# One product of 65 columns in place of two for attention's values, and a VectorE reduction that sums its halves

## The chip, the cores and the metric

The program runs on one core of one Trainium2 chip. The metric is the device time of one execution in microseconds (us), median of several; lower is better. A core has five engines with queues of their own: TensorE (PE, with its weight loads, PEld), VectorE (DVE), ScalarE (ACT), GpSimd (POOL) and SyncE (SP, which here only issues DMA transfers). SBUF is the memory that all of them compute from; PSUM is the memory that TensorE writes its products to.

## What is computed

A cross-attention layer and a routed feed-forward layer, each with a layer norm ahead and a residual behind, over 32 batches of 128 rows and 1024 features. Cut to what matters:

```
h = layernorm(x)
Q = h @ Wq + bq          # 32 heads of 32
K, V = ctx @ Wk + bk, ctx @ Wv + bv    # 8 kv heads of 32, each for 4 query heads
y = softmax(Q K^T / sqrt(32)) V
x = x + y @ Wo + bo
h = layernorm(x)
top_w = softmax of the 16 largest of (h @ Wr^T) @ keys^T     # 64 experts
x = x + 2 * ((h @ A^T) gated by top_w, 8 columns an expert) @ B^T
```

Everything is float32. The kernel keeps that accuracy on TensorE by splitting an operand into a high part (rounded to 16 bits) and a low part (what the rounding left), and multiplying high by high, high by low and low by high.

## The kernel before

**Tiles, iterations and slots.** A tile is one batch of 128 rows. The program is a pipeline over tiles: iteration i works on five tiles at once, each in another stage: `n` (first norm, tile i+1), `a` (queries, keys, values, tile i), `b` (attention, tile i−1), `c` (output projection Wo and second norm, tile i−2), `d` (feed-forward, tile i−3). Iterations −1 to 3 and 31 to 34 are written out, those between run as a loop. Each engine has its own instruction stream, written by hand in the order in which it is to run; semaphores order the engines among each other.

**TensorE's order.** It sets the frame: 56 steps an iteration, 8 for each of the units KV, A, Q0, W0, W1, B, Q1. KV and the two Q are the projections of stage a (L520, L535), W0 and W1 the halves of the projection with Wo (L520), A and B the feed-forward products (L520). Every 7 steps begin a *slot* g, 0 to 7, one for each kv head: `head_scores` makes the scores of kv head g (L624) at the slot's first step, and `times_values` makes the *value products* four steps later, for the head of two slots back. Three small steps lie between: the router product L608, the single product L591 ("m", it spreads maxima over the partitions, and stands inside W0) and the transposition of the keys (L511, "k", in Q1).

**One kv head's way.** Scores (TensorE) → `head_max` (VectorE L865) → exponentials and `probs_high`, a 16-bit copy (ScalarE L1211, L1216, L1202) → `probs_low` (GpSimd L1375) → `turn_probs`, a transposing DMA that SyncE issues → value products two slots later (TensorE L640 to L642) → `head_out` (VectorE). The value products are, for each of four query heads: high probabilities by high values and a column of ones (33 columns, L640), high probabilities by low values, added onto the first 32 of these (32 columns, L641), low probabilities by high values and ones, added (33 columns, L642). The column of ones gives the softmax's denominator. A row of `v_parts` holds high values (32), a one, low values (32) and a spare column, 66 (`VROW`) in all. The result stands in the PSUM bank `pv`, 33 columns a head, and is overwritten in each slot. `head_out` takes the reciprocal of the denominators out of that bank (L874) and multiplies the 4 × 32 columns by it into `o` (L879; the profile calls `o` wq_space, in whose spare room it lies; so do L535's weights).

**From the heads to W0.** When a tile's 8 heads are in `o`, iteration i+1 of the tile splits it: ScalarE's `out_high` (L1244, `on_h`), VectorE's `out_low` (L887, `on_l`), then SyncE's two transposing DMAs (L414), then W0. The last two heads are multiplied in slots 0 and 1 of that iteration, so head_out of slot 1 is the last that this chain waits for.

**What else stands on the engines there.** VectorE, in order: head_out of slot 1; `value_low` (L943); the maxima of slot 2; `out_low`; head_out of slot 2; `keys_values` (L904, L907, and L914, which multiplies an identity matrix by three maxima into `k_stack`, a product of two tensors in SBUF, and feeds L591); the maxima of slot 3; ... head_out of slot 5; `first_residual`, the statistics of the second norm, the maxima of slot 6. GpSimd, in order: the residual's bias; `probs_low` of slots 1 and 2; the low half of the normed x (L1397, `xn`); `probs_low` of 3 and 4; the low half of the context (L1406, `ctx_l`); `probs_low` of 5. ScalarE: slot 1's exponentials, `value_high` (L1224), `out_high`, slot 2's exponentials; in slot 7 the copy of the transposed keys (L1193).

Of the kernel before, what the change touches and what calls it, by code (L numbers as in the profile page):

```python
# [25 lines left out]
ALU = mybir.AluOpType  # L26
ACT = mybir.ActivationFunctionType
AX_X = mybir.AxisListType.X

P = 128  # L30
# [3 lines left out]
HEADS, KV_HEADS, DH = 32, 8, 32  # L34
GROUP = HEADS // KV_HEADS
# [7 lines left out]
VROW = 2 * DH + 2  # L43
# [57 lines left out]
def xattn_ffn_kernel(nc, x, ctx_t, wq, bq, wkv, bkv, wo, bo, a, b, wr, keys_t, out):  # L101
    with ExitStack() as stack:
        def sb(name, shape, dtype=F32):
            return stack.enter_context(nc.sbuf_tensor(name, shape, dtype))

        def sem(name):
            return stack.enter_context(nc.semaphore(name))
# [60 lines left out]
        v_parts = sb("v_parts", [P, KV_HEADS, VROW], F16)  # L168
# [9 lines left out]
        pt = sb("pt", [P, 2, 2 * GROUP, P], F16)  # L178
# [3 lines left out]
        o = spare[WQ][:, 0:2, :].rearrange("p b n -> p (b n)")  # L182
# [22 lines left out]
        def bank(name):  # L205
            return stack.enter_context(nc.psum_tensor(name, [P, HALF], F32))
# [2 lines left out]
        turn = [bank(f"turn{n}") for n in range(2)]  # L209
        scores = [bank(f"scores{n}") for n in range(2)]  # L210
        pv = bank("pv")
        pv_heads = pv[:, 0:GROUP * (DH + 1)].rearrange("p (h d) -> p h d", h=GROUP)


        ident_zero, ident_done = sem("ident_zero"), sem("ident_done")
# [32 lines left out]
        s_ready, s_maxed, s_biased, exp_done = (sem(n) for n in ("s_ready", "s_maxed", "s_biased", "exp_done"))  # L248
        p_hi, p_lo = sem("p_hi"), sem("p_lo")
        pt_turned = [sem(f"pt_turned{n}") for n in range(2)]  # L250
        pv_ready, sum_inverted, o_done = (sem(n) for n in ("pv_ready", "sum_inverted", "o_done"))

        res_biased = sem("res_biased")
        o_hi, o_lo, ot_turned = (sem(n) for n in ("o_hi", "o_lo", "ot_turned"))
# [37 lines left out]
        def head_behind(on, g):  # L292

            if g >= LATE:
                return (8 * on["b"] + g - LATE, g - LATE) if "b" in on else (None, None)
            return (8 * on["c"] + 8 + g - LATE, 8 + g - LATE) if "c" in on else (None, None)
# [201 lines left out]
        def _(pe):  # L498
# [128 lines left out]
            def times_values(on, g):  # L627

                n, head = head_behind(on, g)
                if n is None:  # L630
                    return
                par = g % 2
                if head == 0:
                    pe.wait_ge(v_hi, on["b"] + 1)
                    pe.wait_ge(v_lo, on["b"] + 1)
                pe.wait_ge(pt_turned[par], pairs_behind(on, g))
                pe.wait_ge(o_done, n)
                for j in range(GROUP):
                    dst = pv_heads[:, j, :]
                    pe.matmul(dst[:, 0:DH + 1], pt[:, par, j, :], v_parts[:, head, 0:DH + 1], start=True, stop=False)  # L640
                    pe.matmul(dst[:, 0:DH], pt[:, par, j, :], v_parts[:, head, DH + 1:2 * DH + 1], start=False, stop=False)  # L641
                    m = pe.matmul(dst[:, 0:DH + 1], pt[:, par, GROUP + j, :], v_parts[:, head, 0:DH + 1], start=False, stop=True)  # L642
                m.then_inc(pv_ready, 1)

# [65 lines left out]
        def _(dve):  # L710
# [156 lines left out]
            def head_out(i, on, g):  # L867

                n, head = head_behind(on, g)
                if n is None:  # L870
                    return
                par = g % 2
                dve.wait_ge(pv_ready, n + 1)
                dve.reciprocal(inv_sum[:, par, :], pv_heads[:, :, DH]).then_inc(sum_inverted, 1)  # L874
                if head == 0 and "c" in on:
                    dve.wait_ge(o_hi, on["c"] + 1)
                    dve.wait_ge(o_lo, on["c"] + 1)
                dve.wait_ge(sum_inverted, n + 1)
                dve.tensor_tensor(o[:, head * P:(head + 1) * P].rearrange("p (h d) -> p h d", h=GROUP), pv_heads[:, :, 0:DH],  # L879
                                  inv_sum[:, par, :].unsqueeze(2).broadcast_to([P, GROUP, DH]), ALU.mult).then_inc(o_done, 1)  # L880


# [566 lines left out]
```

## Time and profile before

| what | value |
|---|---|
| median of 3 runs (lowest to highest) | 1538.48 us (1538.1 to 1540.93) |
| the profiled execution's own time | 1539.96 us |
| its span in the trace | 1538.2 us |
| mean granted TensorE clock, share of full speed | 0.966 |
| busy: TensorE | 1408.2 us, 92% of the span |
| busy: VectorE | 1085.1 us, 71% |
| busy: ScalarE | 954.6 us, 62% |
| busy: GpSimd | 587.5 us, 38% |
| chain that ended last: TensorE | 70% |
| value products L640, L641, L642 | 1024 each |
| reciprocals L874 and multiplications L879 | 256 each |

In the page's 40 slices of 38.5 us TensorE is busy 90% or more in 32 on end, the sixth to the 37th; the loop lies in them. Ahead of them weights are loaded and split. Matmul records overlap each other, since a matmul's own 0.18 to 0.38 us is pipelined: what a product costs is the distance from one start to the next, not its duration.

### The profile page before, as it was taken

What the parts mean: (1) busy time and instruction counts of PE and PEld (TensorE: products, weight loads), DVE (VectorE), ACT (ScalarE), POOL (GpSimd) and SP (SyncE); (2) the same over time, 40 slices, a digit from 0 to 9 for tenths busy, and PEclk for the clock granted to TensorE, in tenths of its full rate; (3) what the DMA queues carried; (4) which work ended last, traced back from release to release, by engine and by line L of the source; (5) the groups of instructions that cost most, each with busy time, mean ns of one, the idle gap of its engine ahead of it and who ended that gap; (6) DMA issues with size and microseconds to landing.
All of it is one profiled execution on the core that took longest, in us unless ns stands there. A gap on an engine that the chain in (4) does not pass through costs nothing.

```text
span 1538.2 us, 43726 instructions
## 1 busy us (share of the span) xinstructions
PE 1408.2 (92%) x15435; PEld 925.1 (60%) x15435; DVE 1085.1 (71%) x2235; ACT 954.6 (62%) x1997; POOL 587.5 (38%) x573
## 2 busy tenths in 40 slices
PE   1646799999999999999999999999999999999767
PEld 0425456666666666666666666666666666666433
DVE  7876467777777777777777777777777777776443
ACT  3356866756666666666676666666666666666520
POOL 1123744434444434434434343434443434442320
PEclk9877999999999999999999999999999999999878
DMA  9434588878777788778877777778887877788641
GB/s 361 174 83 94 112 167 183 189 176 201 185 187 174 172 184 192 177 174 191 202 180 185 175 172 187 181 185 183 191 196 182 184 173 175 185 171 176 140 107 42
DMA packets 575513, 267.23 MB, mean 174 GB/s; under 512 B 511819, under 2 KB 552907, under 8 KB 573676
## 3 DMA queue, kind: packets, MB, share of 16 engines
q1 hardware_dynamic: 575468, 266.64, 74.4%
q8 instruction: 27, 0.44, 0.1%
q14 instruction: 18, 0.15, 0.0%
HBM read 91.17 MB, written 33.55 MB: 81 GB/s over the span
## 4 chain that ended last, share of the span: by engine, by line
PE 70%; DVE 10%; ACT 7%; issue 4%; DMA 4%; SPq 3%; POOL 1%; ACTq 0%; DVEq 0%; POOLq 0%
PE lin L520 43%; PE lin L535 16%; ACT wkv_raw L1216 3%; PE scores L624 3%; DMA pt<-wkv_raw 3%; SPq L414 2%; DVE amax L714 2%; PE pv L640 1%; PE pv L642 1%; PE pv L641 1%; DVE score_max L865 1%; DVE z_l L855 1%; PE turn L511 1%; DMA wkv_raw<-on_l 1%; DVE wq_space L746 1%
## 5 line engine op out<-in xcount | busy, mean ns | idle before, releaser
L1375 POOL TENSOR_TENSOR wkv_raw<-wkv_raw 128x512 f16<-128x512 f32 x256 | 296.7, 1159 | 717.3 <-ACT wkv_raw L1202 717.3
L1216 ACT ACTIVATE wkv_raw<-scores,exp_bias,exp_scale 128x128 f32<-128x128 f32 x1024 | 385.7, 457 | 23.9
L520 PE MATMUL lin<-wo_space,wkv_raw 128*128 128x512 f16 x1536 | 374.2, 384 | 15.2 <-DMA wkv_raw<-on_l 15.0
L535 PE MATMUL lin<-xt_h,wq_space 128*128 128x128 f16 x4096 | 381.0, 221 | 1.3 <-DVE wq_space L746 1.3
L535 PE MATMUL lin<-xt_l,wq_space 128*128 128x128 f16 x2048 | 367.1, 221 | 0.0
L535 PEld LDWEIGHTS lin<-xt_h,wq_space 128*128 128x128 f16 x4096 | 318.1, 99 | 8.3 <-issue 1.4
L1211 ACT ACTIVATE exp_bias<-score_max,exp_minus 128x4 f32<-128x4 f32 x256 | 75.6, 295 | 325.9 <-DVE score_max L865 300.4
L865 DVE TENSOR_REDUCE score_max<-scores 128x4 f32<-128x512 f32 x256 | 175.3, 685 | 112.7 <-PE scores L624 112.1
L520 PEld LDWEIGHTS lin<-wo_space,wkv_raw 128*128 128x128 f16 x1536 | 140.0, 98 | 157.5 <-DMA wkv_raw<-on_l 16.1
L535 PEld LDWEIGHTS lin<-xt_l,wq_space 128*128 128x128 f16 x2048 | 202.6, 99 | 0.0
L520 PE MATMUL lin<-a_space 128*128 128x512 f16 x768 | 188.8, 383 | 3.3 <-DMA a_space<-x_l 2.2
L520 PE MATMUL lin<-b_space 128*128 128x512 f16 x768 | 182.2, 381 | 1.4 <-DVE b_space L851 1.4
L1202 ACT ACTIVATE wkv_raw<-wkv_raw 128x512 f16<-128x512 f32 x256 | 161.4, 630 | 25.7 <-DMA pt<-wkv_raw 2.6
L640 PE MATMUL pv<-v_parts,pt 128*128 128x33 f16 x1024 | 104.8, 179 | 37.0 <-DVE wq_space L879 22.3
L640 PEld LDWEIGHTS pv<-v_parts,pt 128*128 128x128 f16 x1024 | 87.8, 96 | 68.9 <-issue 28.8
L520 PEld LDWEIGHTS lin<-b_space 128*128 128x128 f16 x768 | 71.6, 98 | 79.3 <-issue 1.9
L874 DVE RECIPROCAL inv_sum<-pv 128x4 f32<-128x4 f32 x256 | 45.3, 177 | 101.8 <-PE pv L642 101.8
L520 PEld LDWEIGHTS lin<-a_space 128*128 128x128 f16 x768 | 69.5, 98 | 73.9 <-DMA a_space<-x_l 3.4
L624 PE MATMUL scores<-wkv_raw,qt 96*128 96x128 f16 x1024 | 101.1, 221 | 3.4 <-ACT wkv_raw L1193 1.7
L641 PE MATMUL pv<-v_parts,pt 128*128 128x32 f16 x1024 | 103.8, 178 | 0.0
L642 PE MATMUL pv<-v_parts,pt 128*128 128x33 f16 x1024 | 103.7, 178 | 0.0
L1390 POOL TENSOR_TENSOR wq_space<-wq_space,bo_all 128x1024 f32<-128x1024 f32 x32 | 76.1, 2379 | 64.9 <-DMA wq_space<-x 64.9
(141 smaller groups left out, 2430.9 us busy)
## 6 DMA issues: line engine op xcount, KB each, us to landing
qt<-q_kept SPq DMA_DIRECT2D x192, 128.0 KB, 3.0
x_in<-x SPq DMA_DIRECT2D x32, 512.0 KB, 3.8
ctx_raw<-ctx_t SPq DMA_DIRECT2D x32, 512.0 KB, 3.7
q_kept<-qf SPq DMA_DIRECT2D x64, 256.0 KB, 2.5
wq_space<-x SPq DMA_DIRECT2D x32, 512.0 KB, 3.8
x_kept<-wo_space SPq DMA_DIRECT2D x32, 512.0 KB, 3.4
out<-x_kept SPq DMA_DIRECT2D x32, 512.0 KB, 2.9
wq_space<-wq SPq DMA_DIRECT2D x4, 1024.0 KB, 14.1
```

The costliest lines, as they stand in the source:

```text
L520: m = pe.matmul(lin[b][:, :], lhs[:, k, :], rhs[:, block, :], start=(k == 0 and n == 0), stop=(k == last and n == 2))
L535: m = pe.matmul(dst, w[:, KT * h + n, e * P:(e + 1) * P], t[:, n, :], start=False, stop=(n == KT - 1 and p == 2))
L624: m = pe.matmul(scores[g % 2][:, j * P:(j + 1) * P], qt[:, j, g, :], kt[:, g, :], start=True, stop=True)
L640: pe.matmul(dst[:, 0:DH + 1], pt[:, par, j, :], v_parts[:, head, 0:DH + 1], start=True, stop=False)
L641: pe.matmul(dst[:, 0:DH], pt[:, par, j, :], v_parts[:, head, DH + 1:2 * DH + 1], start=False, stop=False)
L642: m = pe.matmul(dst[:, 0:DH + 1], pt[:, par, GROUP + j, :], v_parts[:, head, 0:DH + 1], start=False, stop=True)
L865: dve.tensor_reduce(score_max[:, par, :], heads, AX_X, ALU.max).then_inc(s_maxed, 1)
L1202: act.activation(p_h[par], probs[:, par, :], ACT.Copy).then_inc(p_hi, 1)
L1211: act.activation(exp_bias[:, g % 2, :], score_max[:, g % 2, :], ACT.Copy, scale=exp_minus[:, 0:1]).then_inc(s_biased, 1)
L1216: e = act.activation(probs[:, g % 2, head], scores[g % 2][:, head], ACT.Exp, bias=exp_bias[:, g % 2, j:j + 1], scale=exp_scale[:, 0:1])
L1375: pool.tensor_tensor(p_l[par], probs[:, par, :], p_h[par], ALU.subtract).then_inc(p_lo, 1)
L1390: pool.tensor_tensor(x_res[:, :], x_res[:, :], bo_all[:, :], ALU.add).then_inc(res_biased, 1)
```

## The change

High probabilities meet high values, ones and low values in one product of 65 columns, so that each query head has 65 columns of `pv` (66 with the spare one) instead of 33; low probabilities by high values and ones stay as they are and are added onto the first 33. The product by low values no longer lands on top of the product by high values, so a VectorE reduction adds column d and column d + 33 of each head into `o`, and the multiplication by the reciprocal works in place there. TensorE's wait for `o_done` of the slot before becomes two, for the reciprocal (`sum_inverted`) and for the reduction (`o_summed`), since both read `pv`.

```diff
-        pv_heads = pv[:, 0:GROUP * (DH + 1)].rearrange("p (h d) -> p h d", h=GROUP)
+        pv_heads = pv[:, 0:GROUP * VROW].rearrange("p (h d) -> p h d", h=GROUP)
...
                 pe.wait_ge(pt_turned[par], pairs_behind(on, g))
-                pe.wait_ge(o_done, n)
+                pe.wait_ge(sum_inverted, n)
+                pe.wait_ge(o_summed, n)
                 for j in range(GROUP):
                     dst = pv_heads[:, j, :]
-                    pe.matmul(dst[:, 0:DH + 1], pt[:, par, j, :], v_parts[:, head, 0:DH + 1], start=True, stop=False)
-                    pe.matmul(dst[:, 0:DH], pt[:, par, j, :], v_parts[:, head, DH + 1:2 * DH + 1], start=False, stop=False)
+                    pe.matmul(dst[:, 0:2 * DH + 1], pt[:, par, j, :], v_parts[:, head, 0:2 * DH + 1], start=True, stop=False)
                     m = pe.matmul(dst[:, 0:DH + 1], pt[:, par, GROUP + j, :], v_parts[:, head, 0:DH + 1], start=False, stop=True)
...
+                o_heads = o[:, head * P:(head + 1) * P].rearrange("p (h d) -> p h d", h=GROUP)
+                both = pv_heads.rearrange("p h (s d) -> p h d s", s=2)[:, :, 0:DH, :]
+                dve.tensor_reduce(o_heads, both, AX_X, ALU.add).then_inc(o_summed, 1)
                 dve.wait_ge(sum_inverted, n + 1)
-                dve.tensor_tensor(o[:, head * P:(head + 1) * P].rearrange("p (h d) -> p h d", h=GROUP), pv_heads[:, :, 0:DH],
+                dve.wait_ge(o_summed, n + 1)
+                dve.tensor_tensor(o_heads, o_heads,
                                   inv_sum[:, par, :].unsqueeze(2).broadcast_to([P, GROUP, DH]), ALU.mult).then_inc(o_done, 1)
```

On TensorE, the first products of a value block in the loop read before:

```order
L535 MATMUL lin<-xt_l,wq_space 128x128
L640 MATMUL pv<-v_parts,pt 128x33 [waits o_done,pt_turned1]
L641 MATMUL pv<-v_parts,pt 128x32
L642 MATMUL pv<-v_parts,pt 128x33
L640 MATMUL pv<-v_parts,pt 128x33
```

and now:

```order
L535 MATMUL lin<-xt_l,wq_space 128x128
L641 MATMUL pv<-v_parts,pt 128x65 [waits o_summed,sum_inverted,pt_turned1]
L642 MATMUL pv<-v_parts,pt 128x33
L641 MATMUL pv<-v_parts,pt 128x65
L642 MATMUL pv<-v_parts,pt 128x33
```

A block has eight products instead of twelve, and its first has two waits on VectorE in place of one. Nothing else moves on TensorE.

On VectorE, from head_out of slot 1 to the first operation of `keys_values` behind slot 2, the order before was (L902 and L863 do no arithmetic):

```order
L874 RECIPROCAL inv_sum<-pv 128x4 [waits pv_ready]
L879 TENSOR_TENSOR wq_space<-pv,inv_sum 128x128 [waits sum_inverted]
L943 SCALAR_TENSOR_TENSOR v_parts<-kv,kv_apply,v_parts 128x8x32 [waits v_hi]
L863 REGISTER_ALU
L865 TENSOR_REDUCE score_max<-scores 128x4 [waits s_biased,s_ready]
L887 TENSOR_TENSOR on_l<-wq_space,on_h 128x1024 [waits o_done,o_hi]
L874 RECIPROCAL inv_sum<-pv 128x4 [waits pv_ready]
L879 TENSOR_TENSOR wq_space<-pv,inv_sum 128x128 [waits sum_inverted,o_lo,o_hi]
L902 ISA [waits v_hi]
L904 SCALAR_TENSOR_TENSOR kv<-lin,kv_scale,bkv_all 128x512 [waits kv_rescaled,lin_ready0]
```

and is now:

```order
L874 RECIPROCAL inv_sum<-pv 128x4 [waits pv_ready]
L880 TENSOR_REDUCE wq_space<-pv 128x128
L883 TENSOR_TENSOR wq_space<-wq_space,inv_sum 128x128 [waits o_summed,sum_inverted]
L947 SCALAR_TENSOR_TENSOR v_parts<-kv,kv_apply,v_parts 128x8x32 [waits v_hi]
L863 REGISTER_ALU
L865 TENSOR_REDUCE score_max<-scores 128x4 [waits s_biased,s_ready]
L891 TENSOR_TENSOR on_l<-wq_space,on_h 128x1024 [waits o_done,o_hi]
L874 RECIPROCAL inv_sum<-pv 128x4 [waits pv_ready]
L880 TENSOR_REDUCE wq_space<-pv 128x128 [waits o_lo,o_hi]
L883 TENSOR_TENSOR wq_space<-wq_space,inv_sum 128x128 [waits o_summed,sum_inverted]
L906 ISA [waits v_hi]
L908 SCALAR_TENSOR_TENSOR kv<-lin,kv_scale,bkv_all 128x512 [waits kv_rescaled,lin_ready0]
```

Each head_out has one operation more. The multiplication has a wait more and reads `o` instead of `pv`; in slot 2, where head 0 of the next tile overwrites `o`, the waits for `on_h` and `on_l` stand ahead of the reduction instead of the multiplication.

## Rows read from the trace of the kernel before

**Rows 1.** TensorE's timeline: start us, duration us, engine, line, operation, out<-in, shape, count.

```profile
212.54 0.51 PE L591 MATMUL turn<-k_stack,ones 128*128 128x384 bf16 x1
...
298.45 0.33 PE L591 MATMUL turn<-k_stack,ones 128*128 128x384 bf16 x1
...
341.06 0.33 PE L591 MATMUL turn<-k_stack,ones 128*128 128x384 bf16 x1
...
1412.65 0.33 PE L591 MATMUL turn<-k_stack,ones 128*128 128x384 bf16 x1
```

**Rows 2.** TensorE's timeline, W0's start, slot 5; brackets: idle before, ended by.

```profile
724.45 0.81 PE L520 MATMUL lin<-wo_space,wkv_raw 128*128 128x512 f16 x3
...
734.73 0.81 PE L520 MATMUL lin<-wo_space,wkv_raw 128*128 128x512 f16 x3
735.84 0.19 PE L640 MATMUL pv<-v_parts,pt 128*128 128x33 f16 x1 [0.30 <-DMA pt<-wkv_raw]
```

**Rows 3.** SyncE's queue in the timeline, the second transposition for W0.

```profile
721.01 1.33 SPq L414 DMA_TRANSPOSE wkv_raw<-on_l  x1
```

**Rows 4.** The DMA view: issuing queue, kind, count, median us from issue to landing.

```profile
wkv_raw<-on_l SPq DMA_TRANSPOSE x32, 3.3
```

**Rows 5.** VectorE's timeline, slots 1 to 5 of the same iteration.

```profile
716.78 0.17 DVE L874 RECIPROCAL inv_sum<-pv 128x4 f32<-128x4 f32 x1
716.99 0.29 DVE L879 TENSOR_TENSOR wq_space<-pv,inv_sum 128x128 f32<-128x128 f32 x1
...
718.40 1.23 DVE L887 TENSOR_TENSOR on_l<-wq_space,on_h 128x1024 f16<-128x1024 f32 x1
720.22 0.18 DVE L874 RECIPROCAL inv_sum<-pv 128x4 f32<-128x4 f32 x1 [0.60 <-PE pv L642]
720.54 0.29 DVE L879 TENSOR_TENSOR wq_space<-pv,inv_sum 128x128 f32<-128x128 f32 x1
...
722.37 2.36 DVE L914 TENSOR_TENSOR k_stack<-ident,kv_max 128x384 bf16<-128x384 f16 x1
...
730.90 0.54 DVE L922 TENSOR_REDUCE kv_max_all<-turn 128x3 f32<-128x384 f32 x1
...
736.35 0.18 DVE L874 RECIPROCAL inv_sum<-pv 128x4 f32<-128x4 f32 x1
```

**Rows 6.** ScalarE's timeline, the same iteration.

```profile
717.31 1.06 ACT L1244 ACTIVATE on_h<-wq_space 128x1024 f16<-128x1024 f32 x1 [1.69 <-DVE wq_space L879]
```

**Rows 7.** GpSimd's timeline, the same iteration.

```profile
722.19 2.13 POOL L1397 TENSOR_TENSOR xn<-x_in,xn 128x1024 f16<-128x1024 f32 x1
...
736.39 2.13 POOL L1406 TENSOR_TENSOR ctx_l<-ctx_raw,ctx_h 128x1024 f16<-128x1024 f32 x1 [1.53 <-ACT ctx_raw L1161]
```

**Rows 8.** VectorE's and GpSimd's timelines, another iteration.

```profile
465.26 0.56 DVE L914 TENSOR_TENSOR k_stack<-ident,kv_max 128x384 bf16<-128x384 f16 x1
...
465.28 2.53 POOL L1397 TENSOR_TENSOR xn<-x_in,xn 128x1024 f16<-128x1024 f32 x1
```

**Rows 9.** VectorE's timeline, the first and the last of eight L914.

```profile
336.74 2.02 DVE L914 TENSOR_TENSOR k_stack<-ident,kv_max 128x384 bf16<-128x384 f16 x1
...
1236.82 2.12 DVE L914 TENSOR_TENSOR k_stack<-ident,kv_max 128x384 bf16<-128x384 f16 x1
```

**Rows 10.** Line L879: count, ns minimum/median/maximum, first and last start us.

```profile
L879 DVE TENSOR_TENSOR wq_space<-pv,inv_sum x256: 291/292/294, 89.8 to 1486.9; 128x128 f32<-128x128 f32 x128
```

**Rows 11.** TensorE's timeline, from a value block on, then from the router products on.

```profile
703.62 0.18 PE L640 MATMUL pv<-v_parts,pt 128*128 128x33 f16 x1
...
703.93 0.27 PE L535 MATMUL lin<-xt_h,wq_space 128*128 128x128 f16 x2
...
712.57 0.19 PE L608 MATMUL turn<-wr_hl,a_space 128*128 128x64 f16 x1
...
713.27 1.46 PE L520 MATMUL lin<-a_space 128*128 128x512 f16 x6
```

**Rows 12.** Waits, 213 to 1430 us: who, for whom, us in total, times, longest.

```profile
ACT wkv_raw L1193 <- PE turn L511: 22.0, 28, 0.9
```

More of the change, by code:

```diff
@@ L250, in xattn_ffn_kernel @@
         pt_turned = [sem(f"pt_turned{n}") for n in range(2)]
-        pv_ready, sum_inverted, o_done = (sem(n) for n in ("pv_ready", "sum_inverted", "o_done"))
+        pv_ready, sum_inverted, o_summed, o_done = (sem(n) for n in ("pv_ready", "sum_inverted", "o_summed", "o_done"))
         res_biased = sem("res_biased")
```

## The prediction

> **What bounds the kernel now.** I read the TensorE timeline first, to see what paces an iteration. The product L591 stands once in each. From the first of the even stretch to the last there are 28 iterations in 1412.65 − 212.54 = 1200.11 us, 42.86 each; a short one takes 341.06 − 298.45 = 42.61 [rows 1]. In between, products follow each other without a gap but for one place. In slot 5, ahead of the value products, three products of 0.216 us each end at 734.73 + 0.65 = 735.38, and L640 starts at 735.84: 0.46 us of wait, for the transposed probabilities of slot 3 [rows 2]. So TensorE needs about 42.6 us, and the average iteration waits 0.25 us more. A second place only just does not wait: the first product of W0 starts at 724.45, straight behind the last of Q0, and the transposition that it needs was issued at 721.01 and lands a median 3.3 us later, at 724.31, so 0.14 us early [rows 2 to 4].
>
> Then I followed both back through the timelines of VectorE, ScalarE and GpSimd. Both begin at the same piece of VectorE, the head_out of slot 1 (reciprocal at 716.78, multiplication 716.99 to 717.28) [rows 5].
> - *To W0:* its multiplication releases ScalarE's on_h (717.31 to 718.37) [rows 6], that releases L887 on VectorE (718.40) [rows 5], that the transposition [rows 3].
> - *To the wait in slot 5:* on_h stands ahead of slot 2's exponentials on ScalarE; behind those comes GpSimd's L1397, at 722.19 for 2.13 us [rows 6, 7]. VectorE's L914 starts at 722.37 and takes 2.36 us [rows 5]. In another iteration it starts 0.02 us ahead of L1397 and takes 0.56 us, and then L1397 takes 2.53 [rows 8]. Whichever of these two starts first keeps the other waiting. L1397 was first in 22 of the 27 full iterations, by 2.13 + 0.41 less L914's duration: by 0.52 us in the first of the eight with the longest lead, by 0.42 in the last of them in time [rows 9]. Slot 3's maxima queue behind L914, and the transposed probabilities of slot 3 behind those.
>
> L914 reads two tensors of SBUF; the old multiplication of head_out reads one of PSUM, and never took over 294 ns in 256 times [rows 10]. The new one will read two of SBUF, so I price it as one that GpSimd can hold up.
>
> The Trainium skill (SBUF — State Buffer, Who interferes with whom) says that VectorE and GpSimd share one pair of ports under an exclusive lock, taken by who issues first, and that VectorE asks for it when both inputs lie in SBUF. The trace agrees, with 0.56 against 2.36 us for L914.
>
> **The change, part by part.**
> *Products.* Twelve value products take 703.93 − 703.62 = 0.31 us, 0.0258 each; 24 of 64 columns take 713.27 − 712.57 = 0.70, 0.0292 each; for 65 columns I take 0.0295 [rows 11]. Four heads at 0.0295 + 0.0258 make 0.22 us: 0.09 less a slot, **0.71 us less an iteration**. If nothing else moved, that would be 20 us.
>
> *VectorE.* A reduction over 256 elements of PSUM comes in between. L922 reduces 384 in 0.54 us, and the old multiplication reads 128 of PSUM in 0.29 [rows 5]: 0.98 ns an element, so 256 take 0.41. Its inner step is 33 words, which no row has. Bounds: 0.29 as for 128 elements, and 0.66, as if each element counted twice. I take 0.41, by L922, the nearest row. It starts some 0.10 behind the reciprocal's start, inside the 0.21 that the dependent multiplication needed [rows 5]. The multiplication then waits for two semaphores. With one wait that gap is 0.03 us (716.78 + 0.18 to 716.99), with three 0.14 (720.40 to 720.54) [rows 5]; I take 0.10. It has as many elements as before, 0.29. So it ends 0.10 + 0.41 + 0.10 + 0.29 = 0.90 behind the reciprocal's start, not 0.50: **o_done 0.40 later in every slot**. The bank pv is free for TensorE at 0.51, as before at 0.50, so the two waits that take the place of o_done cost nothing: the next value products come a slot, some 5 us, later.
>
> The Trainium skill (VectorE: DVE Perf Modes, Rules for kernel authors) calls `tensor_reduce` the slowest VectorE operation and advises against it on a hot path. By the rows it costs what other reads of PSUM cost for an element; what counts is where the 0.40 falls.
>
> *Where it falls: W0.* The transposition lands 0.40 later, and TensorE, four value blocks shorter by then, arrives 0.36 earlier. Less the 0.14 of slack, **W0 waits 0.62 us**. So most of the gain goes: 42.61 − 0.71 + 0.62 = 42.52, against 42.86 now, if the wait in slot 5 vanishes.
>
> *The race.* L1397 starts 0.40 later. L914 follows head_out of slot 2, which waits for TensorE: reciprocal 0.36 earlier; then 0.15 (two waits now stand ahead of the reduction) + 0.41 + 0.10 + the 1.83 from the multiplication to L914 (720.54 to 722.37) = 2.49, where 720.22 to 722.37 was 2.15 [rows 5]. Together −0.02. So L1397's lead shrinks by 0.42: of 22 blocked iterations about 5 stay blocked, and three more miss it by 0.02.
>
> *A blocked iteration.* The probabilities of slot 3 come 0.40 later, at 736.24. TensorE gets to slot 5 (W0 shifted by 0.62 − 0.36, less two blocks, 0.18) at 735.46: **0.78 us of wait**. And slot 5's multiplication, at 736.35 + 0.40 + 0.61 = 737.36, meets GpSimd's L1406 (from 736.39, then 736.79 to 738.92) [rows 5, 7] and stands 1.56 us. Behind it on VectorE are first_residual, the second layer norm and slot 6's maxima, 1.96 late in all; ScalarE waits for those, and is then 1.96 − 0.22 (TensorE's own delay) − 0.79 (its slack ahead of the transposed keys, 22.0 us in 28 times [rows 12]) = **0.95 late for the next iteration's** chain to W0. A blocked iteration costs 1.73 in all.
>
> *Start and end.* Heads 0 to 13 run while weights are split and TensorE waits anyhow, and the last multiplication lies ahead of the last W0: 0.5 us in all, an estimate between 0 and 2.
>
> **The sum.** 28 × (42.52 − 42.86) = −9.5; six blocked iterations of 28 (the 5, and one of the three near misses) × 1.73 = +10.4; +0.5: **+1.4 us**. Against the profiled execution's own 1539.96 that is 1541.4; that execution lies 1.5 above the median of the three runs, 1538.48, to which I apply the same difference: **1540 us**, within 0.2% (3.1 us), about what a measurement of this kernel can tell from no change.
>
> **The rivals.**
> - *VectorE always wins the race.* If the reduction of slot 2 starts at 0.10 and not 0.15, and L1397 comes another 0.05 late, nearly no iteration is blocked: −9.5 + 0.5, **1529 us**. For it: 14 of the 22 leads are under 0.40. Against it: four leads of 0.46 to 0.52 need that 0.10.
> - *GpSimd always wins* (the slower side). When on_h comes late, L914 hangs on it too: 0.03 + 1.23 (L887) + 0.10 + 0.41 + 0.10 + 1.83 = 3.70 behind on_h's end, while L1397 stands 722.19 − 718.37 = 3.82 behind it [rows 5 to 7]. VectorE wins by 0.12. **From a reduction of 0.53 us on** it loses every time, and each iteration pays for itself and for the one before: 28 × (1.73 − 0.34) + 0.5 = +39, **1578 us**; at 0.66 us W0 waits 0.25 longer too, 1585. For it: the step of 33 words, and the margin of 0.12. Against it: L922 reads the same memory at 0.98 ns an element.
> - *The wide product costs as much as the two it replaces*, so the change does not do what it says. Then TensorE gains nothing, W0 waits 0.40 − 0.14 = 0.26, leads shrink by some 0.06 only, nearly all iterations stay blocked: about 1578 too. Against it: 0.0292 at 64 columns.
>
> The Trainium skill (SBUF — State Buffer, Specifications) has a rule against this change: lines of PSUM are 8 bytes, and each cross to a new line pays a penalty. By it the reduction, which crosses a line at every element, would be the slow one, and the second rival's 1578 to 1585 would come; no row here reads PSUM in such steps at length, so it stays a rival.
>
> **How the numbers follow.** Mixed race 0.40, with 4 to 10 blocked iterations, 1537 to 1547 (of it 0.21 the same, 0.12 slower, 0.07 faster); VectorE always 0.20; GpSimd always 0.31; no saving 0.05 (0.01 of it the same); anything else 0.04, half faster, half the same. Faster 0.29, same 0.24, slower 0.47. The likeliest single case gives 1540. The range goes from the first rival's 1529 to 1580, just past the second's 1578, and leaves out about 0.2: a shorter reduction, and the one of 0.66.
>
> **What would show it.** Right: eight value products of a slot in 0.22 us; the reduction at 0.41 us, and on_h 0.40 later behind the reciprocal; W0's first product 0.6 us behind Q0's last; L914 at 0.56 us in most iterations and at 2 us in some six, and in those a wait of 0.8 us in slot 5 and slot 5's multiplication at about 1.85 us. It is wrong if the reduction takes over 0.53 us, if L914 is long throughout, or if W0 does not wait.

## The result and the profile after

The changed kernel takes 1533.60 us (median of 20 runs, 1529.32 to 1536.47), the kernel before 1538.21 (20 runs beside them, 1532.63 to 1541.73): the ratio is 0.9974, 95% interval 0.9964 to 0.9983. So it is **faster by 0.26%**, some 4 us, where the prediction's likeliest case had no change (1540 us). The profiled execution took 1535.40 us, its span is 1533.6.

The page of the changed kernel: engine, busy us (share), instructions; then two of its groups (line, engine, operation, tiles, count | busy us, mean ns | idle before).

```profile
PE 1388.7 (91%) x14411; PEld 905.8 (59%) x14411; DVE 1188.5 (78%) x2491; ACT 955.0 (62%) x1997; POOL 594.1 (39%) x573
...
L883 DVE TENSOR_TENSOR wq_space<-wq_space,inv_sum 128x128 f32<-128x128 f32 x256 | 112.1, 438 | 26.8
...
L880 DVE TENSOR_REDUCE wq_space<-pv 128x128 f32<-128x256 f32 x256 | 101.0, 395 | 0.1
```

TensorE has 1024 products less, VectorE 103 us more work: the reduction is 0.395 us, and the multiplication, 0.29 each time before [rows 10], now 0.44 on average.

TensorE's timeline, the product L591 of the first two and the last two iterations that [rows 1] span.

```profile
212.28 0.52 PE L591 MATMUL turn<-k_stack,ones 128*128 128x384 bf16 x1
...
256.18 0.33 PE L591 MATMUL turn<-k_stack,ones 128*128 128x384 bf16 x1
...
1364.30 0.33 PE L591 MATMUL turn<-k_stack,ones 128*128 128x384 bf16 x1
...
1410.34 0.52 PE L591 MATMUL turn<-k_stack,ones 128*128 128x384 bf16 x1
```

The 26 iterations between the second and the third take 1364.30 − 256.18 = 1108.12 us, 42.62 each; before they took 42.87 (L591 at 255.33 and 1369.90). That is 6.5 us. The first and the last of the stretch lose 4.4 (43.90 and 46.04, where they were 42.79 and 42.75), and what lies outside gains 2.5 of that back: 4.6 us between the spans.

An iteration in which VectorE wins the race, in the timelines of GpSimd, VectorE and TensorE (columns as in [rows 1]). The last product of the keys' transposition, from which I count below, ends at 529.50.

```profile
541.10 2.35 POOL L1394 TENSOR_TENSOR wq_space<-wq_space,bo_all 128x1024 f32<-128x1024 f32 x1 [1.49 <-DMA wq_space<-x]
...
541.78 1.72 DVE L987 TENSOR_SCALAR shifted<-score,top_a 128x64 f32<-128x64 f32 x1
...
544.42 0.17 DVE L874 RECIPROCAL inv_sum<-pv 128x4 f32<-128x4 f32 x1
544.51 0.39 DVE L880 TENSOR_REDUCE wq_space<-pv 128x128 f32<-128x256 f32 x1
545.02 0.29 DVE L883 TENSOR_TENSOR wq_space<-wq_space,inv_sum 128x128 f32<-128x128 f32 x1
545.23 0.48 DVE L947 SCALAR_TENSOR_TENSOR v_parts<-kv,kv_apply,v_parts 128x256 f16<-128x256 f32 x1
...
546.43 1.23 DVE L891 TENSOR_TENSOR on_l<-wq_space,on_h 128x1024 f16<-128x1024 f32 x1
...
550.16 0.56 DVE L918 TENSOR_TENSOR k_stack<-ident,kv_max 128x384 bf16<-128x384 f16 x1
...
550.22 2.49 POOL L1401 TENSOR_TENSOR xn<-x_in,xn 128x1024 f16<-128x1024 f32 x1
...
551.90 0.22 PE L535 MATMUL lin<-xt_l,wq_space 128*128 128x128 f16 x1
...
552.49 0.82 PE L520 MATMUL lin<-wo_space,wkv_raw 128*128 128x512 f16 x3 [0.37 <-DMA wkv_raw<-on_l]
```

This is the prediction's picture: the multiplication ends 0.89 us behind the reciprocal's start, L918 (L914 of before) is 0.06 us ahead of GpSimd and takes 0.56, and W0 starts 0.59 behind Q0's last product, 0.53 more than the 0.056 from product to product. Ahead of it stands a row that the prediction did not use: GpSimd's L1394, the residual's bias, holds VectorE's L987, which takes 1.72 us here and 0.25 where it isn't held, and head_out of slot 1 queues behind L987. The kernel before has the same: its L983 (now L987) takes 1.32 to 2.10 us in all 27 full iterations.

A blocked iteration (keys' transposition to 1083.11):

```profile
1103.77 2.13 POOL L1401 TENSOR_TENSOR xn<-x_in,xn 128x1024 f16<-128x1024 f32 x1
...
1103.78 2.54 DVE L918 TENSOR_TENSOR k_stack<-ident,kv_max 128x384 bf16<-128x384 f16 x1
...
1114.80 2.11 PE L520 MATMUL lin<-wo_space,wkv_raw 128*128 128x512 f16 x9
1117.35 0.20 PE L641 MATMUL pv<-v_parts,pt 128*128 128x65 f16 x1 [0.44 <-DMA pt<-wkv_raw]
...
1117.96 2.13 POOL L1410 TENSOR_TENSOR ctx_l<-ctx_raw,ctx_h 128x1024 f16<-128x1024 f32 x1 [1.54 <-ACT ctx_raw L1165]
...
1118.47 1.77 DVE L883 TENSOR_TENSOR wq_space<-wq_space,inv_sum 128x128 f32<-128x128 f32 x1
```

L918 starts 0.01 us too late, slot 5 waits 1117.35 − (1114.80 + 9 × 0.216) = 0.61 us, and slot 5's multiplication is held to 1.77. Six iterations of the 25 full ones are like this. And the one behind it (transposition to 1126.09):

```profile
1138.37 0.25 DVE L987 TENSOR_SCALAR shifted<-score,top_a 128x64 f32<-128x64 f32 x1
...
1138.82 2.35 POOL L1394 TENSOR_TENSOR wq_space<-wq_space,bo_all 128x1024 f32<-128x1024 f32 x1 [1.97 <-DMA wq_space<-x]
...
1140.14 1.17 DVE L883 TENSOR_TENSOR wq_space<-wq_space,inv_sum 128x128 f32<-128x128 f32 x1
...
1141.12 1.21 POOL L1379 TENSOR_TENSOR wkv_raw<-wkv_raw 128x512 f16<-128x512 f32 x1
...
1141.24 1.38 DVE L947 SCALAR_TENSOR_TENSOR v_parts<-kv,kv_apply,v_parts 128x256 f16<-128x256 f32 x1
...
1143.14 1.21 DVE L891 TENSOR_TENSOR on_l<-wq_space,on_h 128x1024 f16<-128x1024 f32 x1
...
1149.02 0.82 PE L520 MATMUL lin<-wo_space,wkv_raw 128*128 128x512 f16 x3 [0.25 <-DMA wkv_raw<-on_l]
```

L1394 comes 12.73 behind the transposition, not 11.60, since the lateness has moved the residual's load. But L987 stands at 12.28 in every iteration, and now it is first. In its place the multiplication of slot 1 is held, and ends 15.22 behind the transposition, **0.59 earlier** than in the first iteration above (15.81). W0 does not get these 0.59. GpSimd's L1379, `probs_low` of slot 1, which follows L1394, now starts 0.12 us ahead of VectorE's `value_low` (L947). That takes 1.38 us instead of 0.48, and `out_low` (L891), which comes behind it and the maxima of slot 2, starts 17.05 behind the transposition, there 16.93. W0 starts 22.93 behind it, there 22.99: nothing of the lateness is left.

### The profile page after: what moved, and what is told of

Its sections match the earlier page's. It is cut to its first block, busy times and chain, and to the rows that moved or that the text cites. A ratio compares the mean times of both kernels' runs of the same rounds, so it can differ in the third digit from the quotient of the medians.

```text
span 1533.6 us, 42242 instructions
## 1 busy us (share of the span) xinstructions
PE 1388.7 (91%) x14411; PEld 905.8 (59%) x14411; DVE 1188.5 (78%) x2491; ACT 955.0 (62%) x1997; POOL 594.1 (39%) x573
## 4 chain that ended last, share of the span: by engine, by line
PE 60%; DVE 15%; DMA 7%; ACT 7%; issue 5%; SPq 4%; POOL 1%; DVEq 0%; ACTq 0%; POOLq 0%
PE lin L520 41%; PE lin L535 11%; DMA wkv_raw<-on_l 5%; SPq L414 3%; PE scores L624 2%; ACT wkv_raw L1220 2%; DVE amax L714 2%; DVE shifted L987 2%; PE pv L641 2%; DVE on_l L891 2%; DMA pt<-wkv_raw 1%; ACT on_h L1248 1%; DVE score_max L865 1%; PE turn L511 1%; PE pv L642 1%
## 5 line engine op out<-in xcount | busy, mean ns | idle before, releaser
L1379 POOL TENSOR_TENSOR wkv_raw<-wkv_raw 128x512 f16<-128x512 f32 x256 | 298.5, 1166 | 682.5 <-ACT wkv_raw L1206 682.5
L883 DVE TENSOR_TENSOR wq_space<-wq_space,inv_sum 128x128 f32<-128x128 f32 x256 | 112.1, 438 | 26.8
L641 PE MATMUL pv<-v_parts,pt 128*128 128x65 f16 x1024 | 93.3, 192 | 36.9 <-DVE wq_space L880 21.3
L641 PEld LDWEIGHTS pv<-v_parts,pt 128*128 128x128 f16 x1024 | 77.8, 98 | 64.0 <-issue 27.3
L880 DVE TENSOR_REDUCE wq_space<-pv 128x128 f32<-128x256 f32 x256 | 101.0, 395 | 0.1
L624 PEld LDWEIGHTS scores<-wkv_raw,qt 96*128 96x128 f16 x1024 | 75.5, 98 | 42.4 <-DMA qt<-q_kept 2.2
L520 PE MATMUL lin<-wkv_h,ctx_h 128*128 128x512 f16 x256 | 99.0, 387 | 0.0
## 6 DMA issues: line engine op xcount, KB each, us to landing
wq_space<-wq SPq DMA_DIRECT2D x4, 1024.0 KB, 14.3
```

The costliest lines, as they stand in the source:

```text
L520: m = pe.matmul(lin[b][:, :], lhs[:, k, :], rhs[:, block, :], start=(k == 0 and n == 0), stop=(k == last and n == 2))
L624: m = pe.matmul(scores[g % 2][:, j * P:(j + 1) * P], qt[:, j, g, :], kt[:, g, :], start=True, stop=True)
L641: pe.matmul(dst[:, 0:2 * DH + 1], pt[:, par, j, :], v_parts[:, head, 0:2 * DH + 1], start=True, stop=False)
L880: dve.tensor_reduce(o_heads, both, AX_X, ALU.add).then_inc(o_summed, 1)
L883: dve.tensor_tensor(o_heads, o_heads, inv_sum[:, par, :].unsqueeze(2).broadcast_to([P, GROUP, DH]), ALU.mult).then_inc(o_done, 1)
L1379: pool.tensor_tensor(p_l[par], probs[:, par, :], p_h[par], ALU.subtract).then_inc(p_lo, 1)
```

## The experiments

Times are medians; an iteration is the mean of 25 in the loop, from the end of one keys' transposition to the next. The kernel before stands at 42.86, the full change at 42.61. Each ratio is to runs of the kernel before beside the run, whose median lay between 1534.57 and 1539.66 us; so times of runs far apart in the table compare by their ratios.

| run | us | ratio to before, 95% | iteration |
|---|---|---|---|
| products only | 1524.65 | 0.9907 (0.9892 to 0.9921) | 42.28 |
| sum only | 1549.81 | 1.0075 (1.0061 to 1.0089) | 43.17 |
| sum in PSUM | 1534.17 | 0.9974 (0.9962 to 0.9986) | 42.59 |
| probabilities first | 1534.18 | 0.9972 (0.9960 to 0.9985) | 42.65 |
| residual early | 1533.96 | 0.9965 (0.9952 to 0.9978) | 42.79 |
| both edits | 1533.90 | 0.9961 (0.9946 to 0.9976) | 42.74 |
| both, sum in PSUM | 1513.89 | 0.9835 (0.9821 to 0.9849) | 42.00 |
| before, both edits | 1527.84 | 0.9931 (0.9919 to 0.9943) | 42.62 |
| before, probabilities first | 1530.63 | 0.9965 (0.9953 to 0.9978) | 42.61 |
| probabilities first, PSUM | 1530.87 | 0.9966 (0.9953 to 0.9978) | 42.46 |
| residual early, PSUM | 1520.92 | 0.9896 (0.9879 to 0.9912) | 42.29 |
| residual late | 1571.22 | 1.0233 (1.0212 to 1.0255) | 44.15 |
| residual 1 us late | 1537.36 | 1.0010 (0.9998 to 1.0022) | 42.63 |

**The two parts apart.** Products only (the low half of the values is left out of the result):

```diff
-                pe.wait_ge(sum_inverted, n)
-                pe.wait_ge(o_summed, n)
+                pe.wait_ge(o_done, n)
...
-                both = pv_heads.rearrange("p h (s d) -> p h d s", s=2)[:, :, 0:DH, :]
-                dve.tensor_reduce(o_heads, both, AX_X, ALU.add).then_inc(o_summed, 1)
                 dve.wait_ge(sum_inverted, n + 1)
-                dve.wait_ge(o_summed, n + 1)
-                dve.tensor_tensor(o_heads, o_heads,
+                dve.tensor_tensor(o_heads, pv_heads[:, :, 0:DH],
```

> One part alone: the product of 65 columns, but no reduction; the multiplication reads the first half straight out of PSUM, as before the change (the low half of the values is left out of the result). Theory A (the race between L914 and L1397 and the chain to W0 return most of TensorE's gain; the reduction is what makes W0 wait, 0.4 us an iteration): value blocks 0.22 us, W0 waits 0.1 us on average, L914 leads shrink by 0.25, so about 14 of 27 iterations stay blocked, at 42.6 us each, the others 42.3: 1528 us, and the reduction costs the full change 5 us. Theory B (the reduction costs nothing, because being later it turns the race): as the full change, 1533 to 1534. Theory C (the value products were hidden anyway): as before the change, 1538.

Sum only:

```diff
-                    pe.matmul(dst[:, 0:2 * DH + 1], pt[:, par, j, :], v_parts[:, head, 0:2 * DH + 1], start=True, stop=False)
-                    m = pe.matmul(dst[:, 0:DH + 1], pt[:, par, GROUP + j, :], v_parts[:, head, 0:DH + 1], start=False, stop=True)
+                    pe.matmul(dst[:, 0:DH + 1], pt[:, par, j, :], v_parts[:, head, 0:DH + 1], start=True, stop=False)
+                    pe.matmul(dst[:, 0:DH + 1], pt[:, par, GROUP + j, :], v_parts[:, head, 0:DH + 1], start=False, stop=True)
+                    m = pe.matmul(dst[:, DH + 1:2 * DH + 1], pt[:, par, j, :], v_parts[:, head, DH + 1:2 * DH + 1], start=True, stop=True)
```

> The other part alone: three products a head as before the change, the two halves kept apart, and the reduction and the in-place multiplication of the change. Theory A: TensorE needs 42.6 us again, W0 waits 0.15 to 0.2, leads shrink by some 0.05 only, so about 20 iterations are blocked and slot 5 starts 0.4 later in each: 43.1 to 43.2 an iteration, 1546 us. Theory B (the later o_done turns the race by itself): most L914 at 0.56 us, 42.8 an iteration, 1537 to 1538.

The products alone gain 0.93%, 14 us; the sum alone costs 0.75%, 12 us. Theory A holds in kind, and both sizes are larger than it said. In the first, L914 is held in 6 of the 25 iterations (expected 14 of 27) and W0 waits 0.17 us on average (0.1). In the second 12 are blocked (20) and W0 waits 0.30 (0.15 to 0.2). Theories B and C fall: with the products unchanged, the reduction and the in-place multiplication cost 12 us, and the value products were not hidden.

**The hold of the multiplication.**

```diff
-                pe.wait_ge(sum_inverted, n)
-                pe.wait_ge(o_summed, n)
+                pe.wait_ge(o_done, n)
...
-                dve.tensor_reduce(o_heads, both, AX_X, ALU.add).then_inc(o_summed, 1)
+                sums = pv[:, 384:512].rearrange("p (h d) -> p h d", h=GROUP)
+                dve.tensor_reduce(sums, both, AX_X, ALU.add).then_inc(o_summed, 1)
...
-                dve.tensor_tensor(o_heads, o_heads,
+                dve.tensor_tensor(o_heads, sums,
```

> The full change, but the reduction writes its sums to unused columns of the same PSUM bank, so the multiplication reads one tensor of PSUM and GpSimd cannot hold it (TensorE waits for o_done, as before the change). Theory A (a blocked iteration costs 0.4 us and leaves nothing to the next one, since the late load of the residual lets VectorE's L987 pass ahead of GpSimd's L1394): all 256 multiplications under 0.3 us, and after a blocked iteration the next is as any other: 1533 to 1534 us, no change against the full change. Theory B (the held multiplication of slot 5 makes the next iteration late, as the prediction had it, and something else covered it): 3 to 6 us less than the full change, 1528 to 1531.

As theory A says, no change. But only 2 of its 25 iterations were blocked, so this run shows less of what follows a blocked one than it was meant to.

**SyncE's queue.**

```diff
                 turn_probs(on, 2)
+                turn_probs(on, 3)
                 if d and not at(i, LAST):
...
                     turn_parts(z_hi, z_lo, on["d"] + 1, z_parts, (zt_h, zt_l), zt_turned)
-                turn_probs(on, 3)
```

> The full change with two items of SyncE's queue swapped: the transposition of slot 3's probabilities ahead of the two of z, which it stood behind. Theory A (the wait in slot 5 comes by way of that queue: L914 long, gates and z_l late, z's transpositions late, slot 3's probabilities behind them): no wait in slot 5 in any iteration although L914 still takes 2.4 us in some six; B does not wait: six times 0.44 us less, 1531 us. Theory B (the probabilities of slot 3 themselves are late, because their maxima stand behind L914): the wait in slot 5 stays, 1533 to 1534.

Slot 5 no longer waits, nor does it in the blocked iteration; but only one of the 25 is blocked here, where some six were expected. The kernel before with the same swap (below) shows the way of that wait better: 24 of its 25 iterations are blocked, and slot 5 waits in none. It came by the queue. The time misses: 1534.18, not 1531. The waits of TensorE from 256 to 1365 us (who, for whom: us in total, times, longest) of the full change:

```profile
PE lin L520 <- DMA wkv_raw<-on_l: 7.6, 23, 0.6
PE pv L641 <- DMA pt<-wkv_raw: 2.6, 6, 0.5
PE pv L641 <- issue: 0.4, 1, 0.4
```

and with slot 3's probabilities first:

```profile
PE lin L520 <- DMA wkv_raw<-on_l: 12.4, 25, 1.0
PE pv L641 <- issue: 0.5, 1, 0.5
PE pv L641 <- DMA pt<-wkv_raw: 0.3, 1, 0.3
```

The second and third rows here are waits of slot 2; slot 5 has none. W0 waits more. The residual's load took 3.8 us to land instead of 3.6 (median of all 32), and a later load goes with fewer blocked iterations and a longer wait at W0: in the full change the six blocked ones are those with L1394 at 11.54 or before. The swap need not be what made the load slower: the load took 3.8 to 3.9 in products only, sum only and sum in PSUM too, and 3.8 in the kernel before. Why it differs from one execution to another stays open.

**The residual early, and what is late next.** SyncE loads the next iteration's residual in slot 6:

```diff
-                if c:
-                    if at(i, 2):
-                        sp.wait_ge(w_lo[WQ], BLOCKS[WQ])
-                    else:
-                        sp.wait_ge(*emptied(i - 1, "W1"))
+                if at(i, 2):
+                    sp.wait_ge(w_lo[WQ], BLOCKS[WQ])
                     sp.dma_start(x_res[:, :], x[on["c"]]).then_inc(res_loaded, 16)
...
                 turn_probs(on, 6)
+                if b and not at(i, 1):
+                    sp.wait_ge(*emptied(i, "W1"))
+                    sp.sem_inc(sync_at, 1)
+                    sp.dma_start(x_res[:, :], x[on["b"]]).then_inc(res_loaded, 16)
```

> The full change; the load of the residual's x for the next iteration is issued by SyncE in slot 6 of the iteration before, so GpSimd's L1394 ends before VectorE's L987 and head_out of slot 1 begin. Theory A (the full change waits at W0 because L1394 holds L987, and L987 head_out of slot 1; taking that away only hands the time on, since ScalarE's copy and slot 2's exponentials come earlier too and L1401 then always starts ahead of L918): head_out of slot 1 ends at 14.3 instead of 15.8 us behind the keys' transposition, W0 waits under 0.2 us, but L918 takes over 2 us in nearly every iteration and slot 5 waits 0.5 us: 42.6 an iteration, 1533 to 1536 us. Theory B (W0's wait is a loss of its own): 0.3 to 0.4 us an iteration less, 1523 to 1526.

> The full change with both edits: the residual's early load, and on SyncE's queue slot 3's probabilities ahead of z. Theory A: L918 is still held in nearly every iteration, but nothing waits for it; W0 waits 0.1 to 0.2, slot 5 not at all: 42.1 an iteration, 1518 to 1522 us. Theory B (the held multiplication of slot 5 makes each next iteration late, as one iteration of the run with slot 3's probabilities first showed, 43.4 us behind a blocked one): 42.6 and more, 1534 or above.

> The kernel before the change, with the same two edits (residual loaded early, slot 3's probabilities first): what the change is worth where neither wait exists. Theory A: TensorE's own 42.6 us an iteration and no wait, 1530 to 1532 us; the full change with both edits then lies 10 us and more below it, near the 0.64 us an iteration that TensorE saves. Theory B (the change saves no more than it did, 4 us, wherever it stands): 1524 to 1526 if the other is at 1520.

> The full change with both edits, and the sums kept in PSUM, so that GpSimd holds no multiplication of head_out. Theory A: as with both edits alone, 1518 to 1522, since what the held multiplication delays has slack. Theory B (the hold of slot 5's multiplication, 1.5 us, reaches the next iteration): clearly below it, by 0.4 us an iteration or 10 us.

Residual early: the time is theory A's, the way is not. GpSimd's L1401 starts ahead of L918 in every iteration, but it now comes so early that it holds slot 2's multiplication (0.96 us instead of 0.29); L918 is held for the rest, 0.9 us in all. What TensorE waits for is probabilities (6.6 us in 15 times, nearly all in slot 2; slot 5 waits in two iterations) and W0 (5.0 us in 17). With both edits theory A falls and theory B comes: 1533.90, 42.74 an iteration. In that run slot 5's multiplication meets GpSimd's L1411 (L1410 of the full change), and slot 2 of the next iteration waits:

```profile
605.62 0.40 DVE L881 TENSOR_REDUCE wq_space<-pv 128x128 f32<-128x256 f32 x1
606.12 1.67 DVE L884 TENSOR_TENSOR wq_space<-wq_space,inv_sum 128x128 f32<-128x128 f32 x1
...
632.38 0.20 PE L642 MATMUL pv<-v_parts,pt 128*128 128x65 f16 x1 [0.55 <-DMA pt<-wkv_raw]
```

With the sums in PSUM as well that is gone, as theory B has it, and the time falls by 20 us, to 1513.89. The edit frees the multiplication of slot 2 together with that of slot 5; which of the two cost more it does not tell. The multiplication at the same place, and L591 of two iterations:

```profile
643.00 0.29 DVE L884 TENSOR_TENSOR wq_space<-pv,inv_sum 128x128 f32<-128x128 f32 x1
...
632.97 0.33 PE L592 MATMUL turn<-k_stack,ones 128*128 128x384 bf16 x1
...
674.93 0.33 PE L592 MATMUL turn<-k_stack,ones 128*128 128x384 bf16 x1
```

674.93 − 632.97 = 41.96: TensorE without a wait. The kernel before with both edits takes 42.61 (L591 at 595.43 and 638.04), also without a wait; its 1527.84 us lie 2.2 below theory A's range. So the change's own gain on TensorE is 0.65 us an iteration, and where nothing takes it back it is worth 1527.84 − 1513.89 = 13.95 us. **This version, 1513.89 us, beats both kernels, by 1.65% and 1.4% (0.9835 / 0.9974).**

Which of the edits it needs:

> The edit of the best run without the early residual: slot 3's probabilities first and the sums in PSUM. Theory A (two of the three edits are of no use while L1394 holds L987 ahead of head_out of slot 1): W0 waits 0.5 to 0.6, 42.5 to 42.6 an iteration, 1530 to 1534 us. Theory B (the sums in PSUM did it): 1514 to 1520.

> The edits of the best run without the swap on SyncE's queue: the residual early and the sums in PSUM. Theory A: L918 held in every iteration, but L1401 starts at 19.9 instead of 20.6, so slot 3's probabilities are transposed 0.7 earlier than in a blocked iteration of the full change: a wait of 0.2 in slot 5, 42.2 an iteration, 1517 to 1520 us. Theory B (without the swap the whole wait of 0.55 stays): 1528 and above.

> The kernel before the change, with the swap on SyncE's queue alone. Theory A (its wait in slot 5 came by way of z's transpositions ahead of slot 3's probabilities): no wait in slot 5, 42.65 an iteration, 1531 to 1533 us. Theory B (slot 3's probabilities are late of themselves): 1537 to 1539.

All three came as theory A has them, but for 0.9 us at the upper end of the second and 0.4 at the lower end of the third. The sums in PSUM and the probabilities first do nothing clear of the intervals as long as W0 waits; the early residual is what lets them count.

**The step that failed, by itself.** First with the load between the two transpositions of x (`residual` is the load with its wait, taken from the head of the iteration):

```diff
-                turn_parts(xn_hi, xn_lo, tile + 1, (xn_h, xn_l), (xt_h, xt_l), xt_turned)
+                on = stages(i)
+                turn_parts(xn_hi, xn_lo, tile + 1, (xn_h,), (xt_h,), xt_turned)
+                if "c" in on and not at(tile, 0):
+                    residual(i, on)
+                sp.dma_start_transpose(xt_l[:, :, :], xn_l).then_inc(xt_turned, 16)
```

> The full change, with the load of the residual's x moved back on SyncE's queue, between the two transpositions of x, so that it starts about 1.6 us later in every iteration, as it does (1.15 us later) behind a blocked one. Prediction's step (lateness passes on to the chain to W0): W0 1.2 to 1.6 us later in each of some 28 iterations, 1565 us or more. Theory A (a load that is late enough lets L987 pass ahead of L1394; then only the multiplication of slot 1 is held, and its end comes no later): head_out of slot 1 ends at 15.5 to 15.7 us behind the keys' transposition, where it ended at 15.8, and the time is that of the full change, 1529 to 1535 us.

1571.22 us: theory A's time did not come, and the number is that of the prediction's step. It doesn't tell the theories apart, since the load took 4.2 us there (3.6 in the full change) and L1394 began 2.3 us late, not 1.2. So once more, with the load held for the probabilities of slot 0:

```diff
                         sp.wait_ge(*emptied(i - 1, "W1"))
+                    if b:
+                        sp.sem_inc(sync_at, 1)
+                        sp.wait_ge(p_hi, 8 * on["b"] + 1)
                     sp.dma_start(x_res[:, :], x[on["c"]]).then_inc(res_loaded, 16)
```

> The full change; SyncE issues the residual's load only when slot 0's probabilities are made, at 9.0 us behind the keys' transposition instead of 7.9, which is where it stands behind a blocked iteration (9.04), in every iteration and without anything else late. Prediction's step (the lateness passes on to W0 in full): 1.1 us an iteration, 1560 us or more. Theory A (L1394 then starts at about 12.7, behind L987 at 12.3; only the multiplication of slot 1 is held, to 15.2 where it ended at 15.8; W0's transposition lands at 22.8 to 22.9 as in any other iteration of the full change): 1530 to 1535 us.

An iteration of this run (transposition to 572.50; lines three higher than in the full change):

```profile
584.79 0.25 DVE L990 TENSOR_SCALAR shifted<-score,top_a 128x64 f32<-128x64 f32 x1
...
585.16 2.36 POOL L1397 TENSOR_TENSOR wq_space<-wq_space,bo_all 128x1024 f32<-128x1024 f32 x1 [2.53 <-DMA wq_space<-x]
...
586.57 1.09 DVE L886 TENSOR_TENSOR wq_space<-wq_space,inv_sum 128x128 f32<-128x128 f32 x1
```

The load is 1.2 us later in every iteration, the multiplication ends at 587.66, 15.16 behind the transposition instead of 15.8, and an iteration takes 42.63 us as against 42.61. The whole is 1537.36, 2.4 above theory A's range and 23 below the step's. By the ratios (1.0010 and 0.9974) it lies 5.5 us above the full change, of which the iterations of the loop make 0.5. The loop began 1.6 us later in the profiled execution; the rest lies in the starts and ends and stays open. Two iterations are blocked here, and each costs the next one 0.6 us: that one waits in slot 2 for its probabilities, and its load is another 0.6 later.

The full change and the three runs with its multiplication in place and L1394 at varied times (probabilities first, residual late, residual 1 us late) give these medians by ranges of L1394's start, in us behind the transposition; 15 of the 100 iterations, nearly all with L1394 after 14.0, are left out:

| L1394 starts | iterations | head_out of slot 1 ends | `out_low` starts | W0's transposition lands |
|---|---|---|---|---|
| 11.54 | 11 | 15.74 | 16.87 | 22.70 |
| 11.73 | 25 | 15.95 | 17.08 | 22.90 |
| 11.99 | 5 | 16.22 | 17.34 | 23.20 |
| 12.56 | 7 | 15.06 | 16.88 | 22.80 |
| 12.72 | 21 | 15.21 | 17.04 | 22.88 |
| 13.29 | 3 | 15.79 | 17.62 | 23.42 |
| 13.78 | 13 | 16.27 | 18.10 | 23.97 |

A later load passes on in full on either side. Where L1394 falls behind L987 there is one step down: of more than a microsecond for head_out of slot 1, but of 0.4 to 0.5 for `out_low` and W0's transposition, since `value_low` takes 1.38 us in every row from 12.56 on and 0.48 in those above. A blocked iteration's lateness of 1.1 us ends just past the step, where W0's transposition lands as it does in front of it; the 2.3 of residual late ends well behind it. The one iteration behind a blocked one in probabilities first does too: L1394 at 13.61, and 43.37 us. In the ten iterations with L1394 at 14.09 or later the multiplication of slot 1 is not held at all (it ends at 14.3 to 14.4), and yet the transposition lands at 23.9 to 24.1 in five and at 25.4 to 26.1 in the others: there `value_low` or `out_low` is held in its place, and in the last five the transposition also stands on SyncE's queue behind that of slot 1's probabilities.

## Why the prediction was wrong

- **The products: right.** A product of 65 columns costs 0.029 us, one of 33 behind it 0.027; a block 0.224 (0.22 forecast), 0.65 us less an iteration (0.71).
- **The reduction and head_out: right.** 0.39 us (0.41), and 0.89 from the reciprocal to the end (0.90). The row for 128 elements and L922 [rows 5] priced 33 words of step well enough. The rule on lines (the Trainium skill, SBUF — State Buffer, Specifications), which the prediction carried over to VectorE's reads of PSUM, is not borne out by this one: 256 elements in such steps cost no more than the contiguous rows gave. The measurement decides.
- **W0: right.** An iteration that is neither blocked nor behind a blocked one takes 42.53 us (42.52 forecast), with 0.56 of wait (0.62).
- **The race: right in kind; that the number fits is luck.** Six of the 25 were blocked, the number in the sum. But the order hangs on hundredths of a microsecond of the load's landing (L1394 at 11.54 is blocked, at 11.55 it is not), and in other runs of this race the number was 1 (probabilities first), 2 (sum in PSUM) and 11 (both of these).
- **A blocked iteration itself: half its size.** 0.61 us of wait in the one shown (0.78), and since an early load is what makes GpSimd win, it comes with a shorter wait at W0: 42.93 − 42.53 = 0.40 in all.
- **The next iteration: the step that failed.** The prediction had slot 5's held multiplication arrive as "0.95 late for the next iteration's chain to W0". The hold was there (1.77 us, 1.85 forecast), ScalarE was 0.9 us late, the residual's load 1.15. But the six iterations behind a blocked one take 42.46 us, 0.07 less than others. The chain to W0 starts at L1394 and the operations of VectorE that it meets, not at ScalarE, and the late load put L1394 behind L987. The two orders have different collisions (L987 in the one; the multiplication and `value_low` in the other), which happen to start `out_low` within 0.12 us of each other. The prediction did not use these rows, although L983 was held in every full iteration of the trace before. It followed the first race between VectorE and GpSimd, and carried the lateness through the second one as if that had one outcome. The lateness itself is real: with both edits, where L1394 is out of the way, the held multiplications of slots 2 and 5 cost 20 us (1533.90 against 1513.89).
- **Both together:** a blocked iteration costs 0.40 − 0.07 = 0.33, not 1.73; six times 1.40 are 8.4 us less than forecast. The starts and ends cost 1.9 us in these two executions, where the prediction had 0.5; it had not looked for the wait of 2.15 us ahead of W0 in the last of these iterations. Two of its 28 iterations at −0.34 are counted there now, 0.7 more. The sum on record, +1.4, less 8.4 and with 1.4 and 0.7 more, is −4.9; measured −4.6.
- **The rivals.** VectorE always first (1529) comes nearest in sign, yet six iterations were blocked. GpSimd always first did not come, nor did a product without gain. The range (1529 to 1580) holds the time. Slower, with 0.47 the largest of the three chances, did not come, and the 0.29 for faster was too low: the case that took 0.40 was the one that came, and only the cost for the next iteration had made it one of no change.

The lock on the ports that VectorE and GpSimd share (the Trainium skill, SBUF — State Buffer, Who interferes with whom) is what both races rest on. The runs agree: with the sum in SBUF the multiplication takes 0.291 to 2.18 us, with the sum in PSUM never over 0.293 where all three edits are made.

## What to carry to other kernels

A saving on the engine that paces the loop is worth what the next wait leaves of it: 0.65 us an iteration here, of which 0.25 was kept until the waits at W0 and in slot 5 and the hold were taken away together. Where two engines exclude each other, work out both orders and the time at which they change places; lateness is not passed on by simple addition there, and what one collision gives back the next can take again, as `value_low` did. And an operation late on a chain, beside a busy GpSimd, may be worth feeding from PSUM rather than from SBUF: here that brought nothing by itself, and 20 us on top of the two edits of SyncE's queue.

## What the runs showed of the hardware beyond that

A wait of TensorE can cost more than its length. In the last iteration that [rows 1] span, one that is written out behind the loop, W0 waits 2.15 us. Windows of the full change (us, busy us by engine, granted clock, DMA):

```profile
1404.60:1406.80 2.20, 0.07 (x2) 0.00 (x0) 0.96 (x3) 2.02 (x5) 0.00 (x0) 1.00 1.27 170
1406.80:1410.70 3.90, 3.88 (x19) 1.68 (x20) 1.99 (x5) 1.11 (x3) 1.15 (x1) 0.59 0.85 119
1410.70:1414.00 3.30, 3.30 (x19) 1.60 (x18) 1.77 (x6) 1.32 (x4) 0.00 (x0) 0.97 0.52 105
```

TensorE stood idle in the first; in the second the clock granted is 0.59 of 2.4 GHz, mostly the lower level of 1.2, and in the third it is back. In the trace six products of W0 go from 1407.83 to 1410.34, 0.42 us each instead of 0.216. That iteration took 46.04 us, 3.3 more than before, for a wait of 2.15.

It is not so each time. In residual late five iterations of the loop wait 2.4 to 2.9 us at W0. In three the clock granted behind the wait was 0.57 to 0.64 over some 4 us, and they took 46.65 to 47.38 us; in the two with waits of 2.44 and 2.47 it stayed at 1.00, and they took 45.14 and 45.03.
